# First stage of a spatio-temporal block: factor products in halves, their place in the order, maxima from the first batch, GpSimd's order at the stage's end

### What is the reference?

```python
def conv(x, cheb, W1, W2, W3, bs, Vs, U1, U2, U3, be, Ve, Theta):   # x: (16, 1024, 12, 16)
    xp = transpose(x, (0, 1, 3, 2))                          # b n f t
    lhs_t = einsum('bnft,n->btf', xp, U1) @ U2
    rhs_t = einsum('f,bnft->bnt', U3, xp)
    E = softmax(einsum('tu,buv->btv', Ve, sigmoid(einsum('btn,bnu->btu', lhs_t, rhs_t) + be)), axis=1)
    x_tat = einsum('bnft,btu->bnfu', xp, E)
    lhs_s = einsum('bnft,t->bnf', x_tat, W1) @ W2
    rhs_s = einsum('f,bnft->btn', W3, x_tat)
    S = softmax(einsum('nm,bmv->bnv', Vs, sigmoid(einsum('bnt,btm->bnm', lhs_s, rhs_s) + bs)), axis=1)
    out = relu(einsum('kbjft,kfo->bjot', einsum('kij,bij,bift->kbjft', cheb, S, x_tat), Theta))
    return transpose(out, (0, 1, 3, 2))
x = x + conv(layernorm_over_nodes(x))
t = tokens(x)
x = from_tokens(t + ffn(layernorm(t)))     # dense layer plus a top-2 mixture of low-rank experts
```

### Which lines change?

The low and high halves of `kx` are each made in two passes, one for each half of the 96 rows' channels, and TensorE waits for each half by itself. `kl`'s low part goes between the two base factors. The last `lr_low` of a batch moves into the next step's factors, and the second transposes alone wait for it. `replicate` goes ahead of the last `y` tile. Both `v_combine` of a step go behind its factors. The maxima of Chebyshev rows and W begin with batch 0 and end in batch 15, where they ended in the passage. GpSimd's last all-reduce goes from the end of the passage to its begin. On the DMA queue, `ua` and `ident` are loaded ahead of x, the loop of middle batches is unrolled, and the second pair of bs tiles is loaded among the y stores of the passage.

```diff
@@ sync @@
-                        sp.dma_start(xf[:, 0], x_b[0]).then_inc(s_x[0], 16)
                         sp.dma_start(ua[:, :, :], a["ua"].rearrange("(t p) c -> p t c", p=P)).then_inc(s["c0"], 16)
                         sp.dma_start(ident[:, :], a["ident"]).then_inc(s["c0"], 16)
+                        sp.dma_start(xf[:, 0], x_b[0]).then_inc(s_x[0], 16)
...
-                            sp.dma_start(cring[:, k], cheb_t[d, k]).then_inc(s_ck[k], 16)
+                            sp.dma_start(cring[:, k], cheb_t[(d + 1) % NT, k]).then_inc(s_ck[k], 16)
...
-                        def second_pair():
-                            for i in range(2):
-                                sp.wait_ge(s_z, 2 + 2 * i)
-                                sp.dma_start(bst[:, i], a["bs"][2 + i]).then_inc(s_bs[i], 16)
...
                                     sp.dma_start(y_d[p, :, t], yt[:, t % 4, :, :]).then_inc(s_yst[t % 4], 16)
-                                    if t == 6:
+                                    if i is None and t in (2, 5):
+                                        sp.wait_ge(s_z, 2 if t == 2 else 4)
+                                        sp.dma_start(bst[:, t // 3], a["bs"][2 + t // 3]).then_inc(s_bs[t // 3], 16)
+                                    if t == (6 if i is None else 7):
                                         sp.wait_ge(s["lrl"], 2 * p + 2)
...
@@ gpsimd @@
+                        pool.wait_ge(s["aC"], 4)
+                        nc.gpsimd.partition_all_reduce(am_all[:, CHEB:9], amax[:, CHEB:9], P, ABSMAX).then_inc(s["allC"], 1)
 
                         def low(f, src):
...
                         low(A_S2, z[:, 0, 0])
                         low(A_S1, zs[:, :])
-                        pool.wait_ge(s["aC"], 4)
-                        nc.gpsimd.partition_all_reduce(am_all[:, CHEB:9], amax[:, CHEB:9], P, ABSMAX).then_inc(s["allC"], 1)
@@ vector, factors @@
+                            if p:
+                                lr_low(p - 1, 1)
 
-                            wait(dve, s["kh"], p)
-                            wait(dve, s["kl"], p)
-                            for h in range(2):
+                            wait(dve, s["kh"], 2 * p)
+                            wait(dve, s["kl"], 2 * p)
+                            def base_factor(h):
                                 nc.vector.tensor_tensor(kf[:, h], er[:, h, 0:12].unsqueeze(1).unsqueeze(3).broadcast_to([HC, K, T, F]),
                                                         thr[:, :, :].unsqueeze(2).broadcast_to([HC, K, T, F]), ALU.mult).then_inc(s["kf"], 1)
+
+                            base_factor(0)
                             dve.wait_ge(s["klh"], p + 1)
                             nc.vector.scalar_tensor_tensor(kl[:, pp, 1], klf[:, :, :], K_UP, kl[:, pp, 0], ALU.mult,
                                                            ALU.subtract).then_inc(s["kll"], 1)
+                            base_factor(1)
                             meanwhile()
-                            dve.wait_ge(s["kh"], p + 1)
-                            nc.vector.scalar_tensor_tensor(kx[:, pp, 1], kf[:, :, :, :, :].rearrange("p h k u o -> p h (k u o)"), K_UP,
-                                                           kx[:, pp, 0], ALU.mult, ALU.subtract).then_inc(s["kl"], 1)
+                            for h in range(2):
+                                dve.wait_ge(s["kh"], 2 * p + h + 1)
+                                nc.vector.scalar_tensor_tensor(kx[:, pp, 1, h], kf[:, h].rearrange("p k u o -> p (k u o)"), K_UP,
+                                                               kx[:, pp, 0, h], ALU.mult, ALU.subtract).then_inc(s["kl"], 1)
@@ vector, step @@
-                                if later:
                                     cheb_max(2 * par, d)
...
-                                cheb_max(2, 0)
-                                y_low(p, 2)
-                                y_low(p, 3)
-                                cheb_max(1, 0)
-                                dve.wait_ge(s["chmax"], K * NT)
-                                nc.vector.tensor_reduce(amax[:, CHEB:CHEB + 1], chmax[:, :, :], AX.XY, ALU.max).then_inc(s["aC"], 1)
-                                for t in range(4, NT):
+                                for t in range(2, NT):
                                     y_low(p, t)
...
-                            if isinstance(i, int) and (i + 1 - V0) % 2:
-                                v_combine(i + 1, 0)
+                            for n in range(2):
+                                v_combine(i, n)
                             dve.wait_ge(s["sq"], 2 * i + 2)
...
                             lr_low(p, 0)
                             split(3)
-                            lr_low(p, 1)
...
-                                if (i + 1 - V0) % 2 == 0:
-                                    v_combine(i + 1, 0)
-                                v_combine(i + 1, 1)
...
+                            if i == B - 1:
+                                dve.wait_ge(s["chmax"], K * NT)
+                                nc.vector.tensor_reduce(amax[:, CHEB:CHEB + 1], chmax[:, :, :], AX.XY, ALU.max).then_inc(s["aC"], 1)
+                                dve.wait_ge(s["wmax"], NT)
+                                nc.vector.tensor_reduce(amax[:, WB:WB + 1], wmax[:, :], AX.X, ALU.max).then_inc(s["aC"], 1)
@@ scalar @@
-                            act.wait_ge(s["kf"], 2 * p + 2)
-                            nc.scalar.activation(kx[:, pp, 0], kf[:, :, :, :, :].rearrange("p h k u o -> p h (k u o)"), ACT.Copy,
-                                                 scale=K_UP).then_inc(s["kh"], 1)
+                            for h in range(2):
+                                act.wait_ge(s["kf"], 2 * p + h + 1)
+                                nc.scalar.activation(kx[:, pp, 0, h], kf[:, h].rearrange("p k u o -> p (k u o)"), ACT.Copy,
+                                                     scale=K_UP).then_inc(s["kh"], 1)
@@ tensor @@
                             for half in range(2):
+                                if t == 0:
+                                    pe.wait_ge(s["kl"], 2 * p + half + 1)
...
                                 if p is not None:
+                                    wait(pe, s["lrl"], 2 * p - 1)
+                                transposes(i, par, 0)
+                                if p is not None:
                                     wait(pe, s["lrl"], 2 * p)
-                                transposes(i, par, 0)
                                 transposes(i, par, 1)
...
-                            if p is not None:
-                                pe.wait_ge(s["kl"], p + 1)
...
-                            for t in range(5, NT):
+                            for t in range(5, NT - 1):
                                 y(p, pp, t)
...
                                 replicate(i)
+                            y(p, pp, NT - 1)
```

More of the change, by code:

```diff
@@ L273, in load_cheb @@
                         def load_cheb(k, d):
-                            sp.dma_start(cring[:, k], cheb_t[d, k]).then_inc(s_ck[k], 16)
-                        for k in range(K):
-                            load_cheb(k, 1)
+                            sp.dma_start(cring[:, k], cheb_t[(d + 1) % NT, k]).then_inc(s_ck[k], 16)
+                        for k in (0, 2, 1):
+                            load_cheb(k, 0)
                         def first_pair():
@@ L304, in step @@
                                             sp.dma_start(lr_d[p, :, g], lrt[64 * g:64 * g + 48, :]).then_inc(s["lrst"], 16)
-                            if not (isinstance(d, int) and d == 0):
-                                after = 0 if isinstance(d, int) and d == NT - 1 else d + 1
-                                wait(sp, s["chmax"], 3 * d - 2 + 2 * par)
+                            if i is not None and d < NT - 1:
+                                sp.wait_ge(s["chmax"], 3 * d + 1 + 2 * par)
                                 for k in ((0,), (2, 1))[par]:
[L309 to L319, removed]
+                                    load_cheb(k, d + 1)
+                        for i in range(B):
+                            if i == B - 1:
+                                first_pair()
+                            step(i, i % 2, i - 1 if i else None, i < B - 2, i // 2)
                         step(None, 0, B - 1, False)
@@ L362, in load_w @@
                         def load_w(d):
-                            pool.wait_ge(s["wmax"], d)
-                            pool.dma_start(wstage[:, :], a["wt"].rearrange("(t p) o -> t p o", p=P)[d + 1]).then_inc(s["w"], 16)
-                        for d in range(1, B // 2 - 1):
+                            t = (d + 1) % NT
+                            wait(pool, s["wmax"], d)
+                            pool.dma_start(wstage[:, :], a["wt"][t * P:(t + 1) * P, :]).then_inc(s["w"], 16)
+                        load_w(1)
+                        for d in range(1, B // 2):
```

(40 more changed lines are left out.)

### What does the profiler show before the change?

One profiled execution on the slowest core, in us unless ns is written; L12 is line 12 of the kernel. 1 busy time (PEld: TensorE's weight loads), 2 busy tenths in 40 slices (PEclk: granted clock), 3 DMA queues, 4 the chain that ended last, 5 costly groups with the idle time before them and its releaser, 6 DMA issues. The chain is left out here.

```text
span 2888.7 us, 62150 instructions
## 1 busy us (share of the span) xinstructions
PE 2757.8 (95%) x21448; PEld 1895.6 (66%) x21448; DVE 2060.0 (71%) x3331; ACT 1495.8 (52%) x2081; POOL 1799.8 (62%) x1533
## 2 busy tenths in 40 slices
PE   8999879999999999999999999999999999959999
PEld 6766646766667666666676666766666766636665
DVE  5888857777767776777777777767767777768652
ACT  5677745555555555555555555555555555532221
POOL 3333326777667776766777767777766777725553
PEclk9999999999999999999999999999999999979999
DMA  5555565454545545554545454554545454453331
GB/s 200 187 191 176 181 205 177 136 178 142 184 133 174 174 137 172 150 174 139 182 130 181 138 184 154 163 165 149 181 132 171 148 171 145 135 145 98 106 96 50
DMA packets 571751, 450.15 MB, mean 156 GB/s; under 512 B 25046, under 2 KB 514646, under 8 KB 571422
## 3 DMA queue, kind: packets, MB, share of 16 engines
q1 hardware_dynamic: 569102, 437.20, 49.0%
q0 software_dynamic: 2320, 8.76, 0.8%
HBM read 376.67 MB, written 69.21 MB: 154 GB/s over the span
## 5 line engine op out<-in xcount | busy, mean ns | idle before, releaser
L1411 PE MATMUL p_l<-vt_split,sig 128*128 128x512 f16 x5376 | 1218.8, 381 | 23.9 <-issue 12.5
L1411 PEld LDWEIGHTS p_l<-vt_split,sig 128*128 128x128 f16 x5376 | 517.9, 98 | 590.8 <-issue 34.4
L1109 POOL TENSOR_TENSOR sig<-z,sig 128x512 f16<-128x512 f32 x381 | 558.1, 1486 | 535.6 <-ACT sig L1306 512.5
L1433 PE MATMUL p_d<-y_split,p_split 128*128 128x192 f16 x9216 | 795.8, 247 | 8.0 <-DVE p_split L1189 8.0
L1433 PEld LDWEIGHTS p_d<-y_split,p_split 128*128 128x128 f16 x9216 | 767.0, 98 | 25.2 <-DVE p_split L1189 9.0
L1185 DVE SCALAR_TENSOR_TENSOR p_k<-cheb_tile,fac,p_c 128x1024 f32<-128x1024 f32 x384 | 479.0, 1275 | 323.1 <-PE p_c L1420 320.8
L1189 DVE TENSOR_TENSOR p_split<-p_k,p_split 128x1024 f16<-128x1024 f32 x384 | 571.1, 1487 | 4.6 <-ACT p_split L1316 3.4
L1316 ACT ACTIVATE p_split<-p_k 128x1024 f16<-128x1024 f32 x384 | 403.7, 1053 | 274.0 <-DVE p_k L1185 265.4
L1294 ACT ACTIVATE z<-z 128x1024 f32<-128x1024 f32 x126 | 132.3, 1050 | 355.4 <-DVE z L1176 355.4
L1306 ACT ACTIVATE sig<-z 128x512 f16<-128x512 f32 x381 | 218.1, 619 | 107.3 <-POOL z L1120 91.1
L1846 PE MATMUL p_o<-z_split,w_split 128*128 128x384 f16 x1536 | 259.4, 326 | 0.0
(11 more groups left out here) (231 smaller groups left out, 3198.2 us busy)
## 6 DMA issues: line engine op xcount, KB each, us to landing
cheb_tile<-in_cheb SPq DMA_DIRECT2D x384, 512.0 KB, 4.8
bs_tile<-in_bs SPq DMA_DIRECT2D x128, 512.0 KB, 3.9
y_scratch<-yt SPq DMA_DIRECT2D x128, 288.0 KB, 2.2
y_split<-y_scratch SPq DMA_DIRECT2D x128, 288.0 KB, 5.0
xf<-in_x SPq DMA_DIRECT2D x16, 768.0 KB, 5.8
cheb_rows<-in_cheb SPq DMA_DIRECT2D x24, 512.0 KB, 4.4
x_res<-in_x SPq DMA_DIRECT2D x128, 96.0 KB, 2.1
x_scratch<-hold SPq DMA_DIRECT2D x128, 96.0 KB, 2.2
```

The lines of the kernel that those rows point to most:

```text
L1109: nc.gpsimd.tensor_tensor(sig[:, par, f, 1], src, sig[:, par, f, 0], ALU.subtract).then_inc(s_lo, 1)
L1411: last = nc.tensor.matmul(p_l[:, bank], sig[:, par, f, w, t * P:(t + 1) * P], vt[:, v, x, t], start=(start and t == 0 and w == 0 and x == ...
L1433: last = nc.tensor.matmul(p_d[:, j % 2, 0:C], pkx[:, w, k, t], yx[:, bp, t, m, k * C:(k + 1) * C], start=(t == 0 and k == 0 and w == 0 and ...
```

### How fast was the old version?

| what | us or share |
|---|---|
| time before, median of three (lowest, highest) | 2895.01 (2887.83, 2897.95) |
| the profiled execution's own time | 2890.56 |
| its span | 2888.7 |
| TensorE matmul busy, whole span | 2757.8 (95%) |
| VectorE / ScalarE / GpSimd busy, whole span | 2060.0 / 1495.8 / 1799.8 |
| 44 to 380 us (batches of the first stage): TensorE / VectorE / ScalarE / GpSimd busy of 336.0 | 307.65 / 280.37 / 238.48 / 113.16 |
| 400 to 440 us (end of the passage, begin of the second stage): TensorE busy of 40.0 | 25.79 |
| mean granted TensorE clock, whole span; 400 to 440 us | 0.986; 0.86 |

### What did the forecast say?

TensorE was taken as busiest in the first stage, losing time to VectorE's factor chain, with GpSimd's all-reduce ending the passage. Gains of 13 + 7 = 20 us took 2895 to 2875 us, expected between 2861 and 2888.

### Did it help?

The kernel needs nearly the same time, 0.3% more.

The changed kernel takes 2902.23 us, the median of 14 runs (2898.78 to 2909.97), beside 2894.41 us for the kernel before (14 runs, 2887.83 to 2899.55). The ratio is 1.003, 95% interval 1.0022 to 1.0039: slower by about 0.3%, 7.8 us by the medians, where 20 us less were forecast. The profiled execution took 2903.55 us with a span of 2901.7 us, 13.0 us over the span before.

The account below looks back on a forecast made before the run.

Parts of the forecast that it names:

- the price of the moved lr pass: Batches: last lr pass behind er and klf; no term in the sum, only a possible 0.7 us in each of 14 batches.
- 13 + 7 us: Gain of 13 us in the first stage's batches, about two thirds of 18.8 us, plus 7 us in the passage.
- the way to a slower kernel: Second transposes held up 0.7 us in 14 batches, GpSimd's issue gaps delaying the passage beyond its gain; about 2905 us, chance 0.05.
- the factor chain bounds the batches: First stage: TensorE, the busiest engine, loses time inside a batch to VectorE's er, klf, kl, kf, kx.
- the two waits that the change aimed at: TensorE's batch waits, 9.7 us for kx's low half and 9.1 us for kl, each to shrink 0.6 to 0.7 us a batch.
- er would be due 2 to 3 us sooner: From batch 6 on, replicate ahead of the last y tile and V combinations behind the factors bring er some 2 to 3 us sooner.
- The passage: Between first and second stage: all-reduce put ahead of the factors lets stage two begin near 407.5, about 7 us gained.
- the feared gap after the all-reduce: Passage: 8.9 us in GpSimd issue should follow the moved all-reduce; first factor some 4 us late, taken up by slack.
- The start: Start of the kernel: the loads' new order is worth under 1 us either way.

### Why was the prediction wrong?

The main cause: VectorE's passes that make klf (kl before it is split into halves) stand still while GpSimd subtracts into xt, the low half of x, and the change put the last lr pass of a batch (VectorE's second pass over the result of `lr_product`) behind them. So TensorE's second transposes waited 18.2 us in 13 batches (1.4 us each, up to 2.1 us) where they had not waited at all. With the lr pass alone put back ahead of er the changed kernel took 2882.01 us, 0.9966 of the kernel before in the same session, where the whole change gives 2902.23 us and 1.003; with klf made from PSUM and every order kept it took 2879.84 us, 0.9965. The falls of the clock alone do not explain the difference: among runs with a mean granted clock of 0.983 the changed kernel took 2901.7 to 2905.9 us and the one with the lr pass put back 2886.6 and 2891.1 us (two runs). The lr pass moved alone in the kernel before cost 35 us (2926.22 us), there with V combinations standing still in front of it, with er late and with more falls of the clock.

The steps, one by one:

- The step that failed is the price of the moved lr pass. The sum of 13 + 7 us held nothing for it; it was named as the way to a slower kernel, with 0.7 us a batch in 14 batches, and measured 1.4 us in 13. It does not end at the transposes either, since ScalarE's copies and its kl come behind them. 0.7 us is about what klf's three passes take in the kernel before (0.40 and 0.26 us); that an instruction's length depends on what GpSimd does at its new place was not asked. So 13 us of gain in the batches became 16.0 us of loss in the profile. That the time came near the 2905 us named for the slower way is luck: there the passage was to lose what it gains, and it gained 4.6 us.
- That the factor chain bounds the batches was right in part. Of the two waits that the change aimed at, the 9.1 us that TensorE waited for kl are gone. Those for kx were to shrink by 0.6 to 0.7 us each, as kx was made in halves; they went from 9.7 us in 11 batches to 7.9 us in 12, and without the wait for the lr pass they are 12.8 us in 14 (lr pass put back) and 10.4 us in 14 (klf from PSUM).
- That er would be due 2 to 3 us sooner was right for batches with V combinations (1.05 us after the last y tile begins in place of 4.00 us in the batches read). What followed from it was wrong. Before, er came when GpSimd's pass was over, or nearly, and it was a V combination that stood still behind that pass: the 1.45 us at 287.67 in the earlier trace rows, read as the combination's length, are 0.69 us of work and the rest of standing still. A sooner er brought klf to that place: 1.1 to 2.05 us in 11 of 14 batches for two passes that take 0.40 us alone.
- The passage was oversized: 7 us forecast, 4.6 us measured. The all-reduce no longer holds up its end (TensorE idle 5.82 us in place of 11.36 us), and the feared gap after the all-reduce did not show, as GpSimd waited 6.87 us for ScalarE there anyway. But now, as far as the trace tells, the last store of y ends the passage, landing 0.54 us before the second stage begins, where it had landed 7.6 us ahead before, and y tiles ran at half the clock. The store took 3.4 us to land where it took 2.3 us before, perhaps because a pair of bs tiles is now loaded among the stores; that was not tried alone.
- The start was right: 0.56 us less up to the third step, with under 1 us forecast.
- With the collision out of the way, by either of the two repairs, the change is worth 0.34 to 0.35%, about 10 us, and not 20. Batches with V combinations at the full clock then take 22.5 to 23.2 us where they took 23.2 to 24.0 us, while batches 2 to 5 gain nothing. But in each of the two profiles two batches ran in part at the half clock and took 29.2 to 29.6 us, some 6.4 us more each. Had they taken 22.8 us like their neighbours, the 14 batches would be 10 to 11 us shorter than before in either profile (an estimate), not far from the 13 us forecast. The timed runs show the same: runs of the kernel with the lr pass put back whose mean granted clock was 0.987 or 0.988 took 2873.1 to 2877.6 us, those at 0.982 or 0.983 took 2886.6 to 2891.1 us.

What makes the clock fall in one batch and not in the next stays open. In the long batch of the changed kernel TensorE had waited 2.07 us for the lr pass, 0.66 us for kx and 0.84 us for yt before it fell; in the kernel with the lr pass put back the clock fell in one batch after waits of 0.81 us for kx and 0.84 us for yt, and other batches with such waits kept the full clock. The waits for yt have grown in all changed versions, from 4.6 us in 15 to 9.0 us in 20 and 10.7 us in 22, perhaps because the V combinations now stand ahead of Newton's steps and the first y pass; that was not tried alone. Of the 19.3 us between the profiled spans of the changed kernel and of that with the lr pass put back, 4.6 us lie in the second and third stage, whose code is the same; one profile of each does not explain them.

### What carries over to other kernels?

Before an instruction is moved to an earlier place, look in the trace at what the other engines do at that place: a pass that is short where it stands can wait for GpSimd where it goes, and everything behind it on its engine waits with it, whoever it works for. A record longer than others of the same shape is a sign of it. Keep an instruction that releases the bottleneck engine ahead of those that may stand still, or take from those the second operand in SBUF. And undo the parts of a change one by one when the sum misses: here one moved line hid the worth of all the others.

### What did the runs show of the hardware?

VectorE's instructions with two operands in SBUF did not share time with GpSimd's tensor_tensor into xt. When GpSimd's was under way, VectorE's stood still until it ended, and its record is long. For two passes of 48 elements a row the tensor_scalar took 1.63 us in one batch (2.05 us in others), the tensor_tensor with both operands in SBUF 1.61 us, each ending about 0.2 us after GpSimd; with one operand in PSUM the tensor_tensor took 0.32 us in the midst of GpSimd's pass. The lr pass, with one operand in PSUM, kept its 0.67 to 0.69 us throughout.

It goes the other way too. Where a VectorE instruction with two operands in SBUF began within 0.1 us of GpSimd's record it kept its length (0.68 us at 201.48 with the lr pass moved alone, 0.74 us at 319.76 in the changed kernel), and GpSimd's record is the longer one: 2.75 and 2.80 us in place of 2.12 us.

A short instruction can stand still as well: a tensor_scalar with four elements a row took 1.07 us beside GpSimd and 0.17 us without. But tensor_scalars with one element a row took 0.15 us each in the midst of GpSimd's subtraction (146.21 to 146.73 us of the changed kernel, the subtraction from 145.79 to 147.91 us).

The Trainium skill, page "SBUF — State Buffer", section "Who interferes with whom", says this in other words: an instruction of VectorE with two inputs in SBUF contends with a GpSimd instruction that reads SBUF, one in a two-port mode, which tensor_scalar can enter, contends with GpSimd, and whichever issues first has the shared ports for its whole length while the other is blocked. This case's traces agree (1.61 and 2.05 us beside 0.32 us). Which of the two cases klf's tensor_scalar is, no run here shows.

The lower level of the clock was dearer than the waits themselves: with the lr pass put back, a batch that ran some 13 us at 1.2 GHz (granted clock 0.77 over the batch) took 29.2 us where its neighbours took 22.8 us, after waits of 0.81 and 0.84 us.
